# A split-precision attention kernel: the axes of its DRAM scratch for queries and keys are put in another order

## The chip, the cores and the metric

The kernel runs on the eight cores of one Trainium2 chip. Each core computes one batch element of eight, from the same weights, and the cores don't exchange data. The metric is the device time of the slowest core, in microseconds; the kernel before takes 269.29 us (median of 3 runs, 269.16 to 269.3). In a core, TensorE (PE) multiplies matrices, VectorE (DVE), ScalarE (ACT) and GpSimd (POOL) do the rest, and SyncE (SP) issues most transfers. Sixteen DMA engines carry the transfers.

## The reference, cut to what matters

One layer: differential attention with a residual and a layer norm, then a soft mixture of 8 experts with a residual and a layer norm. The change touches the way of the queries and keys from their projection to the scores:

```
Q, K = proj(Wq), proj(Wk)                 # 16 heads; a head has 2 branches of 16 channels
Q1, Q2 = split(Q, 2);  K1, K2 = split(K, 2)
A1 = causal(Q1 @ K1.T / 4);  A2 = causal(Q2 @ K2.T / 4)      # 512 x 512 for each head
attn = softmax(A1) - lam * softmax(A2)
O = attn @ V                              # then rms norm by head, and Wo
```

All is float32, and the answer has to be close to float32. Queries and keys are therefore split into a rounded high part and the low rest, and a score is high*high + high*low + low*high in one matmul over a stack of rows.

## The kernel before, in words

**Projection and staging.** The 16 heads are worked on in HG = 4 head groups of GH = 4. For head group `hg`, PE multiplies once for the queries (b = 0) and once for the keys (b = 1): a PSUM tile of 128 rows (4 heads x 2 branches x 16 channels) by 512 tokens (steps Q0, Q1, Q2, QK). Number the eight tiles n = 2*hg + b. ACT rounds a tile into `stage[n % 2][:, 0]` (step QH, L756), DVE writes the rest into `stage[n % 2][:, 1]` (step QL, L950 or L953). SP stores both parts, 256 KB each, in the DRAM scratch `qk_scr` (L458).

**Stacks.** The scores need, for each of 4 heads and 2 branches, 48 rows on 48 partitions: for queries high, high, low, for keys high, low, high. `load_stack` (L434 to L449) reads them from the scratch: for each branch one load of 16 rows (one part, `HIGH`, 128 KB) and one of 32 rows (both parts, `BOTH`, 256 KB). A partition receives its row of all four heads, 4 x 512 tokens = 8 KB. So a head group has four stores (1 MB), and eight loads (1.5 MB, of which 1 MB in the four loads of both parts). There are two stack buffers, by `hg % 2`.

**What waits for what.** `ORDER` is one list of steps, written out ahead, and every engine goes through its own part of it in order. ACT's QH of tile n waits at L753 until both stores of tile n - 2 have landed (`stage_out`), because it writes into the same stage buffer. SP's loads of a head group wait for the stores of its two tiles (L436), and for groups 2 and 3 also for the scores that read the stack buffer last (L439). PE's first score matmul of a head group (L533) waits for its eight loads (L528). POOL's first split of the slot embeddings (L892) waits for all stores (L889), since its target lies over the stage buffers. The QH of tiles 4, 5, 6 and 7 stands in the work of heads 2, 3, 4 and 5, between ACT's softmax exponentials (L773), so ACT does no exponentials while it waits there.

**SP's order.** The stores of tiles 0 and 1; the loads of group 0; the stores of tiles 2 and 3; the loads of group 1; eight loads of constants and of the first expert's weights (0.5 + 0.5 + 0.125 + 1.0 + 1.0 + 1.0 MB and two small ones and one of 32 KB); the stores of tiles 4 and 5; the loads of group 2; the stores of tiles 6 and 7; the loads of group 3. The other experts' weights are issued after the last score (L474).

The shape of a transfer on its two sides, as the program has it (outermost first), is what the change touches:

```
store, SBUF side:   128 partitions x 512 tokens
store, DRAM side:   8 (head, branch) x 16 rows x 512 tokens
load,  both sides:  16 or 32 rows x 4 heads x 512 tokens
```

Of the kernel before, what the change touches and what calls it, by code (L numbers as in the profile page):

```python
# [19 lines left out]
F32 = mybir.dt.float32  # L20
# [6 lines left out]
NB, N, D = 8, 512, 256  # L27
H, DH, DV = 16, 16, 32
# [3 lines left out]
NT, DC, HG, HC = N // P, D // P, HD // P, HID // P  # L32
GH = H // HG
# [131 lines left out]
def layer(nc, t, out):  # L165
    ctx = ExitStack()
    with ctx:
# [3 lines left out]
        def place(name, shape, at, dt=F32):  # L171
            size = (2 if dt is BF16 else 4) * int(np.prod(shape[1:]))
            end = at + (size + 31) // 32 * 32
            assert end <= nc.sbuf_usable_end, (name, end)
            return nc.alloc_sbuf_tensor_at(name, shape, dt, offset=at), end
# [70 lines left out]
        a = base  # L246
        for k in range(AT_SLOTS - 3, AT_SLOTS):
            tensor, a = place(f"attn_t{k}", [P, PAIRS], a)
# [3 lines left out]
        slot_raw, a = place("slot_raw", [P, E, D], top[0] - 4 * PAIRS * (2 * (P_SLOTS - 1) + AT_SLOTS - 3))  # L252
        slot_n, a = place("slot_n", [P, E, D], a)
        slot_gamma, a = place("slot_gamma", [P, D], a)
        lam_in, a = place("lam_in", [P, 2, 2, H, DH], a)
        lam_dot, a = place("lam_dot", [P, 2, H], a)
# [63 lines left out]
        h_hi += [h_hi0, tensor]  # L320

        psum = ctx.enter_context(nc.psum_tensor("psum", [P, 8, 512], F32))
        qk_scr = nc.dram_tensor("qk_scr", [HG, 2, GH, 2, 2 * DH, N], F32).ap()

        s_bank = lambda n: psum[:, n % S_BANKS, :]
        t_bank = lambda n: psum[:, 4 + n % 2, :]
# [9 lines left out]
        def s_seq(h, u):  # L336
            return NU * h + u
# [88 lines left out]
        with nc.Block() as block:  # L426

            @block.sync
            def _(sp):
                sp.dma_start(w_qk[:, 0], t["w_qk"][:, 0]).then_inc(first_in, 16)  # L430
                sp.dma_start(w_qk[:, 1:], t["w_qk"][:, 1:]).then_inc(qk_in, 16)
                sp.dma_start(mask[:], t["mask"]).then_inc(mask_in, 16)

                def load_stack(hg, b):  # L434
                    n = 2 * hg + b
                    sp.wait_ge(stage_out[n % 2], 32 * (n // 2 + 1))  # L436
                    if hg >= 2:

                        sp.wait_ge(scores_ready, s_seq(GH * (hg - 1) - 1, NU - 1) + 1)  # L439
                    else:  # L440

                        sp.wait_ge(stacks_zero[b], hg + 1)
                    view = qk_scr[hg, b].rearrange("h m r n -> m r h n")
                    for m in range(2):
                        for k, parts in STACK_PARTS[b]:
                            rows = slice(64 * m + DH * k, 64 * m + DH * (k + parts.stop - parts.start))
                            stack = (q_stack[hg % 2][rows, m], k_stack[hg % 2][rows])[b]
                            sp.dma_start(stack.bitcast(F32), view[m, DH * parts.start:DH * parts.stop])\
                                .then_inc(stack_in[hg % 2], 16)  # L449

                for kind, a, b in ORDER:
                    if kind != "QL":
                        continue

                    n = 2 * a + b
                    for part, made in enumerate((qk_hi, staged)):
                        sp.wait_ge(made, n + 1)
                        sp.dma_start(qk_scr[a, b].rearrange("h m (l r) n -> l (h m) r n", l=2)[part],  # L458
                                     stage[n % 2][:, part, :].bitcast(F32)).then_inc(stage_out[n % 2], 16)
                    if b == 1:  # L460
                        for k in range(2):
                            load_stack(a, k)
                    if (a, b) == (1, 1):

                        for dst, name, s in ((w_o, "w_o", late_in), (rms_col, "rms_col", late_in),
                                             (head_mean, "head_mean", late_in), (x_res, "x", late_in),
                                             (gamma, "gamma", late_in), (b1_sb, "b1", b_in), (b2_sb, "b2", b_in)):
                            sp.dma_start(dst[:], t[name]).then_inc(s, 16)
                        for e in range(W_EARLY):
                            sp.dma_start(w1_sb[e][:], t["w1"][e]).then_inc(w_in[e], 16)  # L470
                            sp.dma_start(w2_sb[e][:], t["w2"][e]).then_inc(w_in[e], 16)


                sp.wait_ge(scores_ready, NU * H)  # L474
                for e in range(W_EARLY, E):
                    if e == W_EARLY + W_STACKS:

                        sp.wait_ge(sl_ready, 2 * DC)
                    if e >= W_SLOTS:
                        sp.wait_ge(eo_ready, e - W_SLOTS + 1)  # L480
                    sp.dma_start(w1_sb[e % W_SLOTS][:], t["w1"][e]).then_inc(w_in[e], 16)
                    sp.dma_start(w2_sb[e % W_SLOTS][:], t["w2"][e]).then_inc(w_in[e], 16)
                for qt in range(NT):
                    sp.wait_ge(ln_done, qt + 1)
                    sp.dma_start(out[P * qt:P * qt + P, :], x_res[:, qt, :]).then_inc(out_stored, 16)
                sp.wait_ge(out_stored, 16 * NT)
# [708 lines left out]
def build_program(nc, shapes):  # L1195
    t = {k: nc.dram_tensor("in_" + k, shape, F32, kind="ExternalInput").ap() for k, shape in shapes.items()}
    out = nc.dram_tensor("out", (N, D), F32, kind="ExternalOutput").ap()
    layer(nc, t, out)
# [12 lines left out]
```

## Time and profile before

| | |
|---|---|
| time, median of 3 | 269.29 us |
| the profiled execution | 269.57 us, of which 267.8 us are the span from the first to the last instruction of the slowest core (core 5) |
| spans of the eight cores | 264.1 to 267.8 us |
| busy, share of the span | PE 85%, DVE 73%, ACT 59%, POOL 28% |
| moved by DMA | 34.27 MB in 10966 packets; 8640 of them are under 8 KB, 2624 under 2 KB |
| first score matmul | 33.49 us after the start |
| last score matmul | 135.88 us |

The engines' rows of the page show four stages: projection and staging to 33 us, the 16 heads to about 140 us, the output projection and the slot logits to about 185 us, and the experts. The chain of waits is the sequence of work and waits that ended last. A window of the trace gives the busy time of each engine in a stretch, PE's granted clock (1.00 is 2.4 GHz, 0.50 is 1.2 GHz), the mean share of time that the 16 DMA engines were busy, and what they moved. This share counts the time of a packet from its start to its end, packets overlap a little, and so a full load reads 1.00 to 1.10.

### The profile page before, as it was taken

The numbers are of one execution on the slowest core, as the hardware profiler recorded it, in microseconds if no ns is written. First come the engines' busy times: TensorE is split into PE (matmuls) and PEld (weight loads), VectorE is DVE, ScalarE is ACT, GpSimd is POOL, SyncE is SP. The second block draws the span as 40 slices with busy tenths as digits, with TensorE's granted clock in tenths as the row PEclk, the third lists the DMA queues.
The fourth block names the chain that finished last, engine by engine and source line by source line (L and its number), as shares of the span: only waits on it lengthen the run. The fifth ranks groups of instructions, "written<-read, shape, count | busy, mean of one in ns | idle before, by whom it ended". The sixth has DMA issues, their size and how long they took to land.

```text
span 267.8 us, 4390 instructions; the slowest of 8 cores (264.1 to 267.8 us)
## 1 busy us (share of the span) xinstructions
PE 226.6 (85%) x1560; PEld 182.6 (68%) x1560; DVE 196.8 (73%) x410; ACT 158.1 (59%) x446; POOL 73.8 (28%) x97
## 2 busy tenths in 40 slices
PE   0896488995989887987999877998999799999990
PEld 0752256773766666665678665777999799899990
DVE  2164468882687888899784457785799999999955
ACT  1103367782798878787875214784856399795100
POOL 5018001110122323842265128000000029094003
PEclk9998956998699999999999997999999999999996
DMA  6979779996950930000049950000049798000002
GB/s 171 306 225 187 126 202 156 315 346 196 169 173 7 175 61 2 1 1 2 0 143 310 306 188 1 0 0 2 0 130 302 214 308 296 11 0 0 2 1 78
DMA packets 10966, 34.27 MB, mean 128 GB/s; under 512 B 1600, under 2 KB 2624, under 8 KB 8640
## 3 DMA queue, kind: packets, MB, share of 16 engines
q1 hardware_dynamic: 10080, 31.17, 43.7%
q10 hardware_dynamic: 864, 2.82, 3.2%
q8 instruction: 12, 0.20, 0.3%
q14 instruction: 10, 0.08, 0.1%
HBM read 29.26 MB, written 4.72 MB: 127 GB/s over the span
## 4 chain that ended last, share of the span: by engine, by line
PE 39%; DVE 30%; DMA 15%; ACT 10%; issue 3%; POOL 2%; SPq 0%; POOLq 0%; DVEq 0%; ACTq 0%
DMA qk_scr<-stage 9%; PE psum L558 8%; ACT prob L773 6%; DVE w_lo L1120 5%; PE psum L533 4%; PE psum L506 4%; DMA k_stack<-qk_scr 3%; PE psum L579 3%; DVE h_hi L1112 3%; DVE max_run L1124 3%; DVE h_lo L1113 2%; DMA x_t<-in_x_t 2%; DVE neg_max L994 2%; DVE logits L1143 2%; PE psum L614 2%
## 5 line engine op out<-in xcount | busy, mean ns | idle before, releaser
L773 ACT ACTIVATE prob<-psum,neg_max 128x512 f32<-128x512 f32 (+3 forms) x128 | 66.6, 538 | 19.3 <-DVE neg_max L994 12.9
L533 PE MATMUL psum<-k_stack,q_stack 128*128 128x512 f32 (+3 forms) x128 | 42.3, 405 | 14.8 <-ACT prob L773 12.6
L994 DVE TENSOR_REDUCE neg_max<-psum 128x1 f32<-128x384 f32 (+1 forms) x96 | 44.1, 500 | 6.3 <-PE psum L543 5.5
L558 PE MATMUL psum<-ident,prob 128*128 128x128 f32 x320 | 43.2, 276 | 0.0
L533 PEld LDWEIGHTS psum<-k_stack,q_stack 128*128 128x128 f32 x128 | 23.0, 208 | 27.9 <-ACT prob L773 22.8
L873 POOL TENSOR_TENSOR prob<-prob,weight 128x128 f32<-128x128 f32 (+1 forms) x32 | 15.9, 517 | 79.5 <-DVE weight L1009 79.5
L558 PEld LDWEIGHTS psum<-ident,prob 128*128 128x128 f32 x320 | 36.2, 143 | 0.8 <-issue 0.4
L689 PE MATMUL psum<-slots_t,w 128*128 128x128 f32 x256 | 30.0, 275 | 0.9 <-ACT slots_t L817 0.9
L689 PEld LDWEIGHTS psum<-slots_t,w 128*128 128x128 f32 x256 | 29.3, 192 | 1.2 <-issue 1.1
L773 ACT ACTIVATION_READ_ACCUMULATOR prob<-psum,neg_max 128x1 f32 x128 | 27.5, 215 | 0.0
L506 PE MATMUL psum<-x_t,w_qk 128*128 128x256 f32 x64 | 21.0, 456 | 7.4 <-DMA x_t<-in_x_t 7.4
L543 PE MATMUL psum<-mask_b,ident_b 128*128 128x256 bf16 (+1 forms) x80 | 22.5, 281 | 0.0
L845 ACT ACTIVATE w_hi<-w 128x1024 fp32r<-128x1024 f32 x16 | 16.1, 1058 | 9.6 <-PE psum L702 7.4
L1120 DVE TENSOR_TENSOR w_lo<-w,w_hi 128x1024 fp32r<-128x1024 f32 x16 | 21.4, 1380 | 0.2 <-ACT w_hi L845 0.2
L827 ACT ACTIVATE h_sb<-psum,b_sb 128x128 f32<-128x128 f32 x64 | 17.9, 374 | 5.5 <-PE psum L689 5.5
L700 PE MATMUL psum<-w_hi,h_hi 128*128 128x256 f32 x64 | 18.8, 293 | 0.7 <-DVE h_lo L1113 0.6
L506 PEld LDWEIGHTS psum<-x_t,w_qk 128*128 128x128 f32 x64 | 13.4, 235 | 8.6 <-DMA x_t<-in_x_t 7.4
L781 ACT ACTIVATE attn_t<-psum 128x512 f32<-128x512 f32 (+1 forms) x33 | 16.5, 502 | 3.3 <-PE psum L558 3.3
L701 PE MATMUL psum<-w_lo,h_hi 128*128 128x256 f32 x64 | 18.1, 283 | 0.0
L702 PE MATMUL psum<-w_hi,h_lo 128*128 128x256 f32 x64 | 18.1, 282 | 0.0
L756 ACT ACTIVATE stage<-psum 128x512 fp32r<-128x512 f32 x8 | 4.8, 604 | 22.1 <-DMA qk_scr<-stage 13.2
L1000 DVE COPY attn_t<-psum 128x512 f32<-128x512 f32 x15 | 10.3, 686 | 9.4 <-PE psum L558 9.4
(139 smaller groups left out, 461.1 us busy)
## 6 DMA issues: line engine op xcount, KB each, us to landing
w<-in_w SPq DMA_DIRECT2D x16, 1024.0 KB, 9.2
qk_scr<-stage SPq DMA_DIRECT2D x16, 256.0 KB
q_stack<-qk_scr SPq DMA_DIRECT2D x8, 256.0 KB, 5.6
k_stack<-qk_scr SPq DMA_DIRECT2D x8, 256.0 KB, 7.0
slot_raw<-in_slot ACTq DMA_DIRECT2D x1, 1024.0 KB, 12.1
q_stack<-qk_scr SPq DMA_DIRECT2D x8, 128.0 KB, 4.6
k_stack<-qk_scr SPq DMA_DIRECT2D x8, 128.0 KB, 7.5
b_sb<-in_b SPq DMA_DIRECT2D x1, 1024.0 KB, 12.3
```

The source lines that it names most:

```text
L506: last = mm(misc_bank(n)[:, cols], w_qk[:, a, b, c, :], x_t[:, c, cols], start=c == 0, stop=c == DC - 1)
L533: mm(s_bank(n)[:, col:col + KEYS[qt]], q_stack[hg % 2][:, branch, a % GH, P * qt:P * qt + P], k_stack[hg % 2][:, a % GH, 0:KEYS[qt]], star ...
L543: mm(out, ident_b[:], mask_b[:, 0:blocks, :], start=False, stop=True, skip_group_check=True)\
L558: last = mm(t_bank(n)[:, col + P * (qt - j):col + P * (qt - j) + P], prob[a % P_SLOTS][:, branch, P_COL[qt] + P * j:P_COL[qt] + P * j + P] ...
L689: last = mm(h_bank(n)[:, S * q:S * q + S], w1_sb[k][:, c, P * hc:P * hc + P], slots_t[:, c, S * e:S * e + S], start=c == 0, stop=c == DC - 1)
L700: mm(eo_bank(e), hi, w2_hi[e % 2][:, hc, :], start=hc == 0, stop=False)
L701: mm(eo_bank(e), hi, w2_lo[k][:, hc, :], start=False, stop=False)
L702: last = mm(eo_bank(e), lo, w2_hi[e % 2][:, hc, :], start=False, stop=hc == HC - 1)
L773: last = ac(prob[a % P_SLOTS][:, branch, P_COL[qt]:P_COL[qt] + KEYS[qt]], s_bank(n)[:, col:col + KEYS[qt]], ACT.Exp, scale=-1.0, bias=neg_ ...
L827: last = ac(h_sb[e % 2][:, hc, :], h_bank(n)[:, S * q:S * q + S], ACT.Gelu, bias=b1_sb[:, e, hc:hc + 1])
L994: last = v.tensor_reduce(neg_max[:, a, branch, qt:qt + 1], s_bank(n)[:, col:col + KEYS[qt]], AX.X, ALU.min)
L1120: v.tensor_tensor(w2_lo[e % W_SLOTS][:, 4 * k:4 * k + 4, :], w2, w2_hi[e % 2][:, 4 * k:4 * k + 4, :].bitcast(F32), ALU.subtract).then_inc( ...
```

## The change

The scratch has the same elements in another order. Its axes were (group, query or key, head, branch, part and row, token); they become (group, query or key, part, branch, row, head, token). A stack row of four heads, four runs of 2 KB before, lies in one run of 8 KB after. The store of a part writes heads, then (branch, row) pairs, then tokens. The load takes `view[m, parts]`, whose axes are part, row, head, token; where both parts are loaded, the part axis has length 2, and its step (2 x 16 rows) isn't that of 16 rows, so that the two axes are not one. Numbers of transfers, their bytes, their order and all waits stay.

```
-        qk_scr = nc.dram_tensor("qk_scr", [HG, 2, GH, 2, 2 * DH, N], F32).ap()
+        qk_scr = nc.dram_tensor("qk_scr", [HG, 2, 2, 2, DH, GH, N], F32).ap()
...
-                    view = qk_scr[hg, b].rearrange("h m r n -> m r h n")
+                    view = qk_scr[hg, b].rearrange("l m r h n -> m l r h n")
...
-                            sp.dma_start(stack.bitcast(F32), view[m, DH * parts.start:DH * parts.stop])\
+                            sp.dma_start(stack.bitcast(F32), view[m, parts])\
...
-                        sp.dma_start(qk_scr[a, b].rearrange("h m (l r) n -> l (h m) r n", l=2)[part],
+                        sp.dma_start(qk_scr[a, b, part].rearrange("m r h n -> h (m r) n"),
```

The shapes after, outermost first:

```
store, SBUF side:            128 partitions x 512 tokens
store, DRAM side:            4 heads x 32 (branch, row) x 512 tokens
load of one part, DRAM side: 16 rows x 2048
load of both, DRAM side:     2 parts x 16 rows x 2048
load, SBUF side:             16 or 32 partitions x 2048
```

## Rows read from the trace of the kernel before

**Rows 1.** The page, part 4: the chain that ended last, by line.
```profile
DMA qk_scr<-stage 9%; PE psum L558 8%; ACT prob L773 6%; DVE w_lo L1120 5%; PE psum L533 4%; PE psum L506 4%; DMA k_stack<-qk_scr 3%; PE psum L579 3%; DVE h_hi L1112 3%; DVE max_run L1124 3%; DVE h_lo L1113 2%; DMA x_t<-in_x_t 2%; DVE neg_max L994 2%; DVE logits L1143 2%; PE psum L614 2%
```

**Rows 2.** The chain in order of time, 0 to 65 us: start, length, what.
```profile
14.25 8.89 DMA qk_scr<-stage
...
24.44 9.01 DMA k_stack<-qk_scr
...
48.64 15.58 DMA qk_scr<-stage
```

**Rows 3.** SP's issues, 10 to 70 us: start, length, line, what, count.
```profile
11.74 3.36 SPq L458 DMA_DIRECT2D qk_scr<-stage  x4
18.62 1.88 SPq L448 DMA_DIRECT2D q_stack<-qk_scr  x4
23.15 1.71 SPq L448 DMA_DIRECT2D k_stack<-qk_scr  x4
...
47.86 7.78 SPq L458 DMA_DIRECT2D qk_scr<-stage  x4
64.23 1.74 SPq L448 DMA_DIRECT2D q_stack<-qk_scr  x4
```

**Rows 4.** Windows: length, busy of PE, PEld, DVE, ACT, POOL, PEclk, DMA share, GB/s.
```profile
32.00:36.00 4.00, 2.32 (x11) 1.59 (x12) 1.91 (x5) 1.61 (x4) 0.00 (x0) 0.84 0.52 187
60.00:64.00 4.00, 2.47 (x21) 2.02 (x19) 0.00 (x0) 0.19 (x2) 0.00 (x0) 1.00 0.54 208
50.00:57.00 7.00, 6.82 (x45) 4.91 (x44) 6.01 (x16) 6.01 (x24) 1.54 (x4) 1.00 1.04 414
22.00:30.00 8.00, 3.95 (x7) 1.51 (x8) 5.54 (x11) 2.66 (x5) 3.99 (x2) 0.79 1.05 144
65.00:74.00 9.00, 8.32 (x36) 6.40 (x37) 6.71 (x17) 6.05 (x21) 1.45 (x4) 0.62 1.01 176
```

**Rows 5.** DMA issues: size of one, median us from issue to landing.
```profile
w<-in_w SPq DMA_DIRECT2D x16, 1024.0 KB, 9.2
...
k_stack<-qk_scr SPq DMA_DIRECT2D x8, 256.0 KB, 7.0
...
out<-x_res SPq DMA_DIRECT2D x4, 128.0 KB, 2.5
```

**Rows 6.** The instructions at qk_scr: count, ns of one (least/median/most).
```profile
L458 SPq DMA_DIRECT2D qk_scr<-stage x16: 570/586/853, 11.7 to 73.2; - x16
L448 SPq DMA_DIRECT2D k_stack<-qk_scr x16: 303/426/432, 23.2 to 90.2; - x16
```

**Rows 7.** PE's timeline, L533: the first score matmul of heads 0, 4, 5, 6, 8, 12.
```profile
33.49 0.49 PE L533 MATMUL psum<-k_stack,q_stack 128*128 128x512 f32 x1 [1.85 <-DMA k_stack<-qk_scr]
...
55.70 0.58 PE L533 MATMUL psum<-k_stack,q_stack 128*128 128x512 f32 x1
...
65.56 0.80 PE L533 MATMUL psum<-k_stack,q_stack 128*128 128x512 f32 x1 [3.09 <-ACT prob L773]
...
74.27 0.48 PE L533 MATMUL psum<-k_stack,q_stack 128*128 128x512 f32 x1
...
86.88 0.48 PE L533 MATMUL psum<-k_stack,q_stack 128*128 128x512 f32 x1
...
111.66 0.47 PE L533 MATMUL psum<-k_stack,q_stack 128*128 128x512 f32 x1
```

**Rows 8.** ACT's timeline, L756: the rounding of tiles 4, 6 and 7.
```profile
47.23 0.60 ACT L756 ACTIVATE stage<-psum 128x512 fp32r<-128x512 f32 x1 [1.23 <-PE psum L506]
...
64.24 0.60 ACT L756 ACTIVATE stage<-psum 128x512 fp32r<-128x512 f32 x1 [4.04 <-DMA qk_scr<-stage]
71.82 0.60 ACT L756 ACTIVATE stage<-psum 128x512 fp32r<-128x512 f32 x1 [1.05 <-PE psum L506]
```

**Rows 9.** POOL's timeline: the first split piece, and the scaling behind it.
```profile
86.07 0.61 POOL L892 CAST sn_hi<-sn_t 128x512 fp32r<-128x512 f32 x1
91.37 0.97 POOL L873 TENSOR_TENSOR prob<-prob,weight 128x128 f32<-128x128 f32 x2 [4.69 <-DVE weight L1009]
```

## The prediction

> **What bounds the kernel now.** I read the chain of waits first, by line and then in order of time. A tenth of the span hangs on the scratch [rows 1], in two places: the start, where stores and loads lead to the first score matmul [rows 2, 7], and a stretch of 15.58 us from 48.64, in which ACT at last stands idle for 4.04 us, until the stores of tile 4 have landed at 64.2 [rows 2, 8]. PE then starts head 5 after 3.09 us of idle time, and in the nine microseconds behind it its granted clock is 0.62 on average, mostly the 1.2 GHz level [rows 4, 7]. Later head groups find their stacks ready. So the round trip through DRAM has little slack: what makes it slower shows at once.
>
> Next I read SP's issues and the windows, to see what a store and a load cost on the DMA engines. Two kinds of stretch stand out [rows 4]. Where only stores are left (32 to 36, 60 to 64) the share is 0.52 to 0.54 and 187 to 208 GB/s move: as if eight of sixteen engines worked, at 23 to 26 GB/s each. Where the constants and weights load (50 to 57), all sixteen are busy, at 414/16 = 25.9 GB/s each. A store's DRAM side begins with an axis of 8, a weight load with 128 partitions. Where the stack loads run (22 to 30, 65 to 74) the share is full, but only 144 to 176 GB/s move, 9 to 11 per engine; their outermost axis is 16 or 32. So the trace reads as if the outermost axis of the two sides sets how many engines a transfer gets. A store also takes 586 ns to issue, a load 426 [rows 6].
>
> The stretch of 60 to 64 shows the queue's order too: tiles 4 and 5 were issued from 47.86 on [rows 3], and half of the engines still carry 1 MB of stores when the other half has finished the weights ahead of them. Each engine works its own share off in order of issue.
>
> **The change part by part.** *Issue and bytes:* nothing is added; 16 stores and 32 loads as before.
>
> *Stores.* The outermost DRAM axis becomes 4. No row shows a transfer with 4 or 2 there. Bounds: it keeps 8 engines (cost 0), or it gets 4. I take 4, as the store rows are the nearest, and 25.5 GB/s per engine, out of their 23.4 to 26. Two tiles (1 MB) then hold four engines for 10.3 us instead of eight for 5.1 (256 KB / 4 / 25.5 = 2.57 us a store).
>
> *Loads of one part.* Outermost 16 as before; the runs are 8 KB. Between the present rate of 10 GB/s per engine (0.82 us) and the weights' rate (0.32 us) I take 0.82, the rate of stack loads [rows 4].
>
> *Loads of both parts.* The outermost DRAM axis is the part, of length 2; it was 32 rows. Bounds: 16 engines at the weights' rate, 0.63 us (a gain: 256 KB at 144 to 176 GB/s take 1.5 to 1.8 now); two engines at the stack loads' 10 GB/s, 13.1 us; two at 25.5, 5.14 us. I take the last: run length and rate are those of the weights, and 51 GB/s in all stays far below the 144 that these partitions take now. Four of them and four small ones make 4 x 5.14 + 4 x 0.82 = 23.9 us for a head group, where the 9.01 us of the chain stand now [rows 2].
>
> If the four store engines include the two load engines, all this stands in one queue: 10.3 + 23.9 = 34.2 us for each head group, 137 us in all, about what the whole attention takes. That I assume. The Trainium skill, DMA: Bandwidth & Descriptors, "Why a DMA increments its semaphore by 16 and not by 1", says that a transfer issued by SP runs on the largest number up to 16 that divides both sides' slowest axis of more than one element, and on the lowest-numbered engines. By that it is 8 now, which the share of 0.52 to 0.54 bears out, and 4 and 2 after; had the trace shown a full share during stores, I would have dropped it, and the sum would go the way of the second rival.
>
> **The sum**, along that queue. A transfer lands about 2 us after its last byte (a 128 KB output store takes 2.5 us [rows 5], of which 0.3 are its transfer at 414 GB/s).
> - Tiles 0 and 1 landed at 18.62 and 23.15, as the loads' issues show [rows 3]. Stores now 2.6 and 5.1 longer: 21.2 and 28.3; the engines are free at 26.3.
> - Group 0's loads end at 50.2 and land at 52.2. Head 0 starts at 52.2 instead of 33.49: +18.7.
> - Tiles 2 and 3 are staged long before: engines free at 60.5. Group 1's loads end at 84.4, land at 86.4. Head 4 could start at 52.2 + 22.2 = 74.4 [rows 7]; it starts at 86.4: +30.7.
> - Constants, 4.36 MB over 16 engines at 25.9: 10.5 us, to 94.9. Tile 4 lands at 94.9 + 5.1 + 2 = 102.0, tile 5 at 107.2. ACT gets to tile 6 some 4.5 us into head 4, at 91, and waits, with the exponentials of heads 4 and 5 behind it, so that PE gets no free score banks. Head 5 starts 37.8 later than before, at 103.4, as the rounding does (102.0 for 64.2). Tile 7's rounding (6.3 into head 5 [rows 7, 8], 109.7) finds tile 5 landed.
> - Group 2's loads follow tile 5 at 105.2, end at 129.1, land at 131.1. Head 8 could start at 103.4 + 21.3 = 124.7; it starts at 131.1: +44.2.
> - Tiles 6 and 7 end at 139.4, group 3's loads at 163.3, landed 165.3. Head 12 could start at 131.1 + 24.8 = 155.9, or some 6 later, since POOL waits for tile 7 (141.4) ahead of the scaling that it did at 91.4, 4.5 into head 8 [rows 9]. It starts at 165.3: +53.6.
>
> From head 12 on nothing uses the scratch. One thing more: after each long wait PE ran at its lower level, and head 5 took 8.7 us instead of the 6.3 of its neighbours [rows 7]. Of the new waits only the last one has that on the path, +2.3; behind the others the next load hides it. Span 267.8 + 53.6 + 2.3 = 323.7, with the 1.8 around it 325.5. The profiled execution is 0.3 above the median: **325 us**.
>
> **The rivals.**
> - *Only the stores lose engines.* Loads of both parts spread over 16 rows, as they do now. For it: the rows inside a part are 16. Against it: the part axis lies outside. Then the start is 5.1 later, and tile 4, behind two pairs of stores and its own, lands 5.1 + 5.1 + 2.6 = 12.8 later, which is head 5's delay; group 2 is loaded in time. 282 us.
> - *Longer runs win (the other side).* The layout doesn't set the number of engines, and 8 KB runs load at the weights' 414 GB/s: 1.5 MB in 3.8 us instead of 9. For it: the stack loads with 2 KB runs are the slowest stretches. Against it: stores with 2 KB runs reach 26 GB/s per engine, so the run length isn't what holds the loads; all sixteen write 16 or 32 partitions. At the start the 1.85 us of PE's idle time would go (33.49 - 1.85 = 31.6 is when PE's earlier work ends), at head 5 the 3.09 and the slow clock's 2.3, as 10 us less would stand ahead of tile 4: 262 us. It decides if stores stay at 8 engines.
> - *Hidden.* Layout doesn't matter for engines, and loads stay held by their few partitions: 269 us.
> - *Worse.* Two engines load at the stack loads' 10 GB/s: 4 x 8 us more for each of four groups, some 450 us.
>
> **How the numbers follow.** My case 0.86, stores alone 0.05, longer runs 0.04, hidden 0.02, worse 0.03. In my case the queue from 26.3 to 163.3 is 4 x 23.9 + 3 x 10.3 + 10.5 = 137. At 25.9 GB/s, with small loads at that rate, it is 127; at the stores' lowest 23.4, 149; the other waits' slow clock can add 2 x 2.3, and a shorter landing or faster lone engines may take another 10 to 15 off. So 300 to 350, which holds 0.93 of it, 0.80 of all. This kernel's measurement tells no less than 0.2% from no change. Faster 0.04 (longer runs), same 0.02 (hidden), slower 0.94.
>
> **What would show it.** The windows with stores alone would have a share near 0.25 and 100 GB/s, those with loads of both parts 0.12 and 50 GB/s; a 256 KB stack load would land some 15 to 25 us after its issue instead of 7. Issues of these loads would take as long as the stores' [rows 6]. PE's first matmul of heads 0, 4, 8 and 12 would wait for k_stack, and ACT at tile 6 for the stores. Packets fall by 2304, as 3072 of 2 KB become 768. Wrong it would be if loads kept the full share; or if they ran on two engines other than the stores', as then stores and loads would overlap and the time fall towards 300.

## The result and the profile after

The changed kernel takes 325.79 us (median of 4 executions) against 269.3 us in the same comparison: a ratio of 1.2091, 95% interval 1.2065 to 1.2116. It is slower by 56.5 us. The profiled execution took 326.47 us; its slowest core (core 7) has a span of 324.7.

The page of the changed kernel, the line on packets and the chain that ended last, by engine and by line:

```profile
DMA packets 8374, 34.27 MB, mean 106 GB/s; under 512 B 1312, under 2 KB 2336, under 8 KB 5280
...
DMA 28%; PE 27%; DVE 19%; SPq 19%; ACT 4%; issue 2%; POOL 1%; POOLq 0%; DVEq 0%; ACTq 0%
DMA qk_scr<-stage 19%; SPq L458 10%; DMA k_stack<-qk_scr 6%; SPq L468 5%; PE psum L558 5%; DVE w_lo L1120 4%; DMA w_qk<-in_w_qk 2%; DVE h_hi L1112 2%; DVE max_run L1124 2%; PE psum L533 2%; PE psum L506 2%; DVE h_lo L1113 2%; PE psum L579 2%; SPq L448 2%; DVE logits L1143 2%
```

The scratch's share of the chain was a tenth [rows 1] and is now some two fifths, if SP's stretched issues (L458, L468, L448) are counted in. The same bytes move in fewer and longer packets.

Windows of the changed kernel, in the columns of [rows 4]: a stretch in which almost only stores move (22 to 25), and the loads of group 3 alone (150 to 165).

```profile
22.00:25.00 3.00, 0.00 (x0) 0.00 (x0) 0.27 (x1) 0.60 (x1) 3.00 (x2) 1.00 0.26 102
...
150.00:165.00 15.00, 12.50 (x107) 9.25 (x105) 11.83 (x28) 9.73 (x35) 7.33 (x7) 1.00 0.13 55
```

Stores now have a share of 0.26 and 102 GB/s, where they had 0.52 to 0.54 and 187 to 208 [rows 4]: four engines for eight. Loads of both parts have 0.13 and 55 GB/s: two for sixteen. Per engine that is 25 to 28 GB/s in both.

SP's issues of the changed kernel, as [rows 3]:

```profile
13.05 3.63 SPq L458 DMA_DIRECT2D qk_scr<-stage  x4
24.10 2.28 SPq L448 DMA_DIRECT2D q_stack<-qk_scr  x4
29.42 2.26 SPq L448 DMA_DIRECT2D k_stack<-qk_scr  x4
31.73 19.22 SPq L458 DMA_DIRECT2D qk_scr<-stage  x4
56.87 2.21 SPq L448 DMA_DIRECT2D q_stack<-qk_scr  x4
62.00 2.25 SPq L448 DMA_DIRECT2D k_stack<-qk_scr  x4
...
111.54 2.25 SPq L448 DMA_DIRECT2D k_stack<-qk_scr  x4
...
144.67 2.25 SPq L448 DMA_DIRECT2D k_stack<-qk_scr  x4
```

PE's first score matmul of heads 0, 4, 5, 8 and 12, as [rows 7]:

```profile
51.84 0.79 PE L533 MATMUL psum<-k_stack,q_stack 128*128 128x512 f32 x1 [14.19 <-DMA k_stack<-qk_scr]
...
91.08 0.79 PE L533 MATMUL psum<-k_stack,q_stack 128*128 128x512 f32 x1 [16.00 <-DMA k_stack<-qk_scr]
...
107.74 0.79 PE L533 MATMUL psum<-k_stack,q_stack 128*128 128x512 f32 x1 [8.98 <-ACT prob L773]
...
134.12 0.79 PE L533 MATMUL psum<-k_stack,q_stack 128*128 128x512 f32 x1 [5.75 <-DMA k_stack<-qk_scr]
...
167.08 0.79 PE L533 MATMUL psum<-k_stack,q_stack 128*128 128x512 f32 x1 [3.01 <-DMA k_stack<-qk_scr]
```

Every head group now begins with a wait for its stack; before, only the first did [rows 7]. ACT's rounding of tile 6 and POOL's first split piece, as [rows 8, 9], show the two other waits:

```profile
106.42 0.60 ACT L756 ACTIVATE stage<-psum 128x512 fp32r<-128x512 f32 x1 [10.96 <-DMA qk_scr<-stage]
```

```profile
144.76 0.61 POOL L892 CAST sn_hi<-sn_t 128x512 fp32r<-128x512 f32 x1 [17.40 <-issue]
145.45 0.97 POOL L873 TENSOR_TENSOR prob<-prob,weight 128x128 f32<-128x128 f32 x2
```

From head 12 to the end it is 324.7 - 167.08 = 157.6 us, where it was 267.8 - 111.66 = 156.1: the loss is made ahead of head 12, and behind it is 1.5 us, which head 12 itself takes more (7.88 for 6.42 us to the start of head 13) at a lower granted clock (0.61 on average).

In the first runs with late constants (below), and in some other executions, some cores had a lower clock than the rest; where a run has no ratio or a wide one, the verdict rests on the positions in its profile.

### The profile page after: what moved, and what is told of

Same layout as the page of the kernel before. It is cut to its first block, busy times and chain, and to the rows that moved or that the text cites. A ratio compares the mean times of both kernels' runs of the same rounds, so it can differ in the third digit from the quotient of the medians.

```text
span 324.7 us, 4390 instructions; the slowest of 8 cores (320.9 to 324.7 us)
## 1 busy us (share of the span) xinstructions
PE 235.1 (72%) x1560; PEld 189.3 (58%) x1560; DVE 195.8 (60%) x410; ACT 158.8 (49%) x446; POOL 73.8 (23%) x97
## 2 busy tenths in 40 slices
DMA packets 8374, 34.27 MB, mean 106 GB/s; under 512 B 1312, under 2 KB 2336, under 8 KB 5280
## 4 chain that ended last, share of the span: by engine, by line
DMA 28%; PE 27%; DVE 19%; SPq 19%; ACT 4%; issue 2%; POOL 1%; POOLq 0%; DVEq 0%; ACTq 0%
DMA qk_scr<-stage 19%; SPq L458 10%; DMA k_stack<-qk_scr 6%; SPq L468 5%; PE psum L558 5%; DVE w_lo L1120 4%; DMA w_qk<-in_w_qk 2%; DVE h_hi L1112 2%; DVE max_run L1124 2%; PE psum L533 2%; PE psum L506 2%; DVE h_lo L1113 2%; PE psum L579 2%; SPq L448 2%; DVE logits L1143 2%
## 5 line engine op out<-in xcount | busy, mean ns | idle before, releaser
L533 PE MATMUL psum<-k_stack,q_stack 128*128 128x512 f32 (+3 forms) x128 | 44.9, 428 | 57.3 <-DMA k_stack<-qk_scr 39.0
L533 PEld LDWEIGHTS psum<-k_stack,q_stack 128*128 128x128 f32 x128 | 24.9, 223 | 69.3 <-DMA k_stack<-qk_scr 40.1
L558 PE MATMUL psum<-ident,prob 128*128 128x128 f32 x320 | 47.0, 292 | 2.3 <-POOL prob L873 2.3
L558 PEld LDWEIGHTS psum<-ident,prob 128*128 128x128 f32 x320 | 39.4, 152 | 3.2 <-issue 2.9
L689 PEld LDWEIGHTS psum<-slots_t,w 128*128 128x128 f32 x256 | 29.3, 192 | 1.2 <-issue 1.2
L543 PE MATMUL psum<-mask_b,ident_b 128*128 128x256 bf16 (+1 forms) x80 | 23.5, 293 | 0.0
L756 ACT ACTIVATE stage<-psum 128x512 fp32r<-128x512 f32 x8 | 4.8, 604 | 34.3 <-DMA qk_scr<-stage 24.7
L950 DVE SCALAR_TENSOR_TENSOR stage<-psum,stage 128x512 fp32r<-128x512 f32 x4 | 2.8, 691 | 29.8 <-ACT stage L756 29.8
L1000 DVE COPY attn_t<-psum 128x512 f32<-128x512 f32 x15 | 10.3, 686 | 16.1 <-PE psum L558 16.1
```

What stands on the lines that cost most here:

```text
L533: mm(s_bank(n)[:, col:col + KEYS[qt]], q_stack[hg % 2][:, branch, a % GH, P * qt:P * qt + P], k_stack[hg % 2][:, a % GH, 0:KEYS[qt]], star ...
L543: mm(out, ident_b[:], mask_b[:, 0:blocks, :], start=False, stop=True, skip_group_check=True)\
L558: last = mm(t_bank(n)[:, col + P * (qt - j):col + P * (qt - j) + P], prob[a % P_SLOTS][:, branch, P_COL[qt] + P * j:P_COL[qt] + P * j + P] ...
L689: last = mm(h_bank(n)[:, S * q:S * q + S], w1_sb[k][:, c, P * hc:P * hc + P], slots_t[:, c, S * e:S * e + S], start=c == 0, stop=c == DC - 1)
```

## The experiments

**Loads of one part only.** The new layout; each load of both parts becomes two.

```
-                        for k, parts in STACK_PARTS[b]:
+                        for k, part in enumerate(((0, 0, 1), (0, 1, 0))[b]):
...
-                            sp.dma_start(stack.bitcast(F32), view[m, parts])\
+                            sp.dma_start(stack.bitcast(F32), view[m, part])\
```

> The new layout as it is, but each load of both parts is made as two loads of one part (16 rows each), so 48 loads instead of 32; addresses, bytes and order stay. Theory 1 (the outermost axis common to both sides sets the number of DMA engines): every load is back on 16 engines and a group's loads take about 9 us instead of 23; stores stay on 4 engines. That is the price of the rival 'only the stores lose engines': 282 us, 276 to 286. Theory 2 (the new order of addresses in DRAM is slow by itself): the time stays within 5 us of 325.8.

284.3 us, ratio 1.0523 (1.0461 to 1.0585), which on 269.3 is 283.4. The same addresses are read, in 48 transfers instead of 32, and 42 us are gone. That rules the order of addresses out as the cause of the slow loads, and it is the price that the rival "only the stores lose engines" had (282). In this run's profile the long wait that is left is ACT's at tile 6, for the stores:

```profile
77.95 0.60 ACT L756 ACTIVATE stage<-psum 128x512 fp32r<-128x512 f32 x1 [10.58 <-DMA qk_scr<-stage]
```

**Stores by head.** The loads as changed; each store becomes four of 32 rows.

```
+                        for h in range(GH):
+                            sp.dma_start(qk_scr[a, b, part].rearrange("m r h n -> h (m r) n")[h],
+                                         stage[n % 2][32 * h:32 * h + 32, part, :].bitcast(F32))\
```

> The new layout with loads as changed, but each store of a part is made as four stores, one for a head (32 rows of 2 KB, 64 KB each); addresses and bytes stay. Theory 1: stores run on 16 engines, two tiles take some 3 us instead of 10.3, limited by SP's issues (16 of 0.43 us); loads of both parts stay on 2 engines, 20.6 us for a group. The queue on engines 0 and 1 is then 4 x 23.9 + 3 x 2.6 + 10.5: some 25 to 30 us above before, 292 to 300 us. Theory 2: 320 to 330 us.

305.85 us in its fastest execution, with no ratio: 20 below the changed kernel, on the side of theory 1, but 6 above its range. The profile shows where: with group 1's loads issued up to 54.1 us, head 4 starts at 81.28, 29.3 after the k loads' first issue at 51.94; in groups 2 and 3 that is 23.8 and 24.3. Group 1's loads are the ones with constants behind them. The run "late constants" below was made for that.

**Both.** All transfers on 16 engines, new layout.

> Both of the former: stores by head, loads of 16 rows; the new layout with all transfers on 16 engines. Theory 1 with loads held by their 16 partitions (144 to 176 GB/s): about the time of before or up to 5 us under it, 264 to 270 us, as a pair of tiles is stored in 3 instead of 5.1 us. Theory 1 with loads made faster by 8 KB runs (414 GB/s): 260 to 264 us, and windows with loads alone show more than 250 GB/s. Theory 2: 320 or more.

272.47 us, ratio 1.0078 (1.0042 to 1.0114): nearly all of the loss is gone, but it is 0.8% above the kernel before and above the 264 to 270 us expected. Head 0 starts at 34.46 (33.49 before), and ACT still waits at tile 6. The window of group 0's loads, and that wait:

```profile
21.00:28.00 7.00, 4.33 (x10) 1.44 (x8) 4.91 (x6) 2.66 (x5) 5.62 (x3) 1.00 1.05 153
```

```profile
65.59 0.60 ACT L758 ACTIVATE stage<-psum 128x512 fp32r<-128x512 f32 x1 [3.12 <-DMA qk_scr<-stage]
```

Runs of 8 KB onto 16 partitions move 153 GB/s at a full share, no more than the 144 to 176 of 2 KB runs [rows 4], and far from the weights' 414. The rival "longer runs win" fell: run length is not what holds the stack loads.

**Stores in two.** Loads of 16 rows; a store becomes two of 64 partitions, with 2 heads outermost in DRAM.

> The loads of 16 rows, and each store of a part made as two stores, one for two heads (outermost axis 2 on the DRAM side, 64 partitions on the other). Theory 1: each runs on 2 engines, 256 KB take 5.14 us instead of 2.57, a pair of tiles 20.6 us: slower than with loads of 16 rows alone by 25 to 32 us, 302 to 315 us, and windows with stores alone show a share of 0.13 and 50 GB/s. A rival by which it is the size or the number of the transfers that counts, or in which more transfers in flight are faster: not slower than with loads of 16 rows alone.

Ratio 1.1791 (1.1633 to 1.1949), 317.5 us on 269.3: 34 above the run with whole stores, where theory 1 had 25 to 32 (302 to 315 us). Halving a transfer made it slower, as theory 1 has it, because its outermost axis was halved too; by the size or the number of transfers it would not have been. A window with its stores alone, from 25 to 30 us, has the 0.13 and 50 GB/s expected:

```profile
25.00:30.00 5.00, 0.00 (x0) 0.00 (x0) 0.00 (x0) 0.00 (x0) 2.79 (x2) 0.83 0.13 52
```

**A count that shows the number of engines.** The pages of seven kernels say how many packets are under 512 B. If a transfer leaves one small packet on each engine it runs on, the kernel before has 16 x 8 for its stores and 32 x 16 for its loads, and 960 are left for all else. With that one number the others follow: the changed kernel 960 + 16 x 4 + 16 x 16 + 16 x 2 = 1312; loads of one part 960 + 64 + 48 x 16 = 1792; stores by head 960 + 64 x 16 + 288 = 2272; both 2752; stores in two 960 + 32 x 2 + 768 = 1792; one-run stores (below) 960 + 16 x 16 + 768 = 1984. The pages, in the order before, loads of one part, stores by head, both, stores in two, one-run stores:

```profile
DMA packets 10966, 34.27 MB, mean 128 GB/s; under 512 B 1600, under 2 KB 2624, under 8 KB 8640
```

```profile
DMA packets 8854, 34.27 MB, mean 121 GB/s; under 512 B 1792, under 2 KB 2816, under 8 KB 5760
```

```profile
DMA packets 9334, 34.27 MB, mean 113 GB/s; under 512 B 2272, under 2 KB 3296, under 8 KB 6240
```

```profile
DMA packets 9814, 34.27 MB, mean 127 GB/s; under 512 B 2752, under 2 KB 3776, under 8 KB 6720
```

```profile
DMA packets 8854, 34.27 MB, mean 109 GB/s; under 512 B 1792, under 2 KB 2816, under 8 KB 5760
```

```profile
DMA packets 9046, 34.27 MB, mean 129 GB/s; under 512 B 1984, under 2 KB 3008, under 8 KB 5952
```

All agree to the packet, with 2, 4, 8 and 16 engines. The Trainium skill, DMA: Bandwidth & Descriptors, "Why a DMA increments its semaphore by 16 and not by 1", says that each engine taking part ends its share with a write of one to the semaphore, and that their number is the largest up to 16 that divides the slowest axes of both sides. These counts agree with that.

**Late constants.** The changed kernel, four of the early constants (3.18 million bytes, which the expectations call 3.03 MB) behind the loads of group 3; the other five (1.18 million) stay.

```
-                                             (gamma, "gamma", late_in), (b1_sb, "b1", b_in), (b2_sb, "b2", b_in)):
+                                             (gamma, "gamma", late_in)):
+                    if (a, b) == (HG - 1, 1):
+                        for dst, name, s in ((b1_sb, "b1", b_in), (b2_sb, "b2", b_in)):
```

> The changed kernel, but four of the eight early constant loads (3.03 MB: both biases of the experts and the first expert's two weights) are issued behind the loads of group 3; the other five rows, 1.1 MB, stay. In the profile of the changed kernel group 1's loads landed at 91.1, 4.7 us later than my sum had them, while the constants were in flight. Theory Q (one queue by engine, the constants only stand behind group 1's loads): head 4 starts at 91 as before, tile 4 lands 7.7 us earlier, the time falls by 7.7 us less what other waits take, 316 to 320 us. Theory S (the constants share the two engines with the loads ahead of them): head 4 starts at 86 to 88, and the time falls by the same 7 to 8 us or some 2 more. Theory N (constants have no part): 325.8 us.

Ratio 1.1737, but 1.1469 to 1.2005 wide, so its positions count. Head 4 starts at 87.29, as theory S has it and not theory Q (91), head 5 at 96.39, and group 3's loads are now the late ones.

**Constants behind the last score.** The same, but issued where no scratch transfer is in flight.

> The changed kernel with the four constant loads (3.03 MB) issued after the last score, ahead of the other experts' weights, where no store or load of the scratch is in flight. With them behind group 3's loads, group 1's loads landed 4 us earlier than in the changed kernel (86.9 for 91.1), and group 3's landed some 5.6 us later than their queue would have them (161.4; tile 7's stores landed at 133.3, and 22.5 us of loads and 2 us of landing make 155.8). Theory S (16-engine transfers issued behind a 2-engine load slow it): head 12 starts at 155 to 157, 312 to 315 us. Theory Q (constants only stand behind what was issued ahead of them): head 12 starts at 161 still, 317 to 319 us.

Ratio 1.1696 (1.1649 to 1.1742), 315.0 us on 269.3. Issue of group 3's k loads (SP) and start of head 12 (PE), first with the constants behind these loads, then without:

```profile
133.28 2.26 SPq L448 DMA_DIRECT2D k_stack<-qk_scr  x4
...
161.51 0.80 PE L536 MATMUL psum<-k_stack,q_stack 128*128 128x512 f32 x1 [7.95 <-DMA k_stack<-qk_scr]
```

```profile
134.84 2.26 SPq L448 DMA_DIRECT2D k_stack<-qk_scr  x4
...
157.30 0.80 PE L535 MATMUL psum<-k_stack,q_stack 128*128 128x512 f32 x1 [2.91 <-DMA k_stack<-qk_scr]
```

That is 28.2 and 22.5 us. In the changed kernel the same distance is 22.4 for group 0, 29.1 for group 1 (4.36 MB of constants behind it), 22.6 and 22.4 for groups 2 and 3; with 1.18 MB behind group 1 it is 25.2 in both runs here. All eight cores show it: for group 3, 28.0 to 28.5 us from tile 7's landing with the constants behind, 22.4 to 22.6 without. Theory S holds for constants: issued behind a group's loads, they slow these by 2.7 to 6.7 us for 1.2 to 4.4 MB.

They don't move ahead of time on the two engines, as tile 5 still lands 20.5 us behind head 4's start in the changed kernel, about the full 10.5 of the constants and 10.3 of four stores. What changes is the rate. The trace has the time at which each engine's share of a transfer landed. In the changed kernel the load of both parts that landed at 81.3 took 4.9 us, while only the loads were in flight; the one that landed at 90.3 took 8.4 us, while the other engines moved constants. The windows of the two:

```profile
76.40:81.30 4.90, 0.00 (x0) 0.00 (x0) 1.22 (x3) 1.88 (x9) 0.00 (x0) 0.63 0.13 54
82.00:90.40 8.40, 0.00 (x0) 0.00 (x0) 0.00 (x0) 0.00 (x0) 0.00 (x0) 0.50 0.98 239
```

The 8 KB packets took 311 ns in the first (median), 552 in the second, and 313 where the constants of the kernel before load alone (50 to 57 [rows 4]). So these loads and the constants slow each other. What they share isn't shown. Stores on sixteen engines don't do it: in the run "stores by head", group 0 and 2 have 1 MB of them behind their loads and take 24.6 and 23.8 us from the k loads' first issue, group 3 has none and takes 24.3.

**Two ways to the better kernel.** The kernel before with the four constants behind group 3's loads:

> The kernel before with the same four constant loads behind the loads of group 3. In it ACT stood idle for 4.04 us at tile 6, until the stores of tile 4 landed behind 4.4 MB of constants, and PE then ran head 5 at its lower clock. If the constants in that queue are the cause: ACT doesn't wait there, PE's 3.09 us and some 2.3 us of the slow clock go, 263 to 265 us. If the stores alone on eight engines are: within 1 us of before.

> The kernel before with the four constant loads behind the loads of group 3, timed in more rounds. The profile of the first look shows head 5 starting at 63.1 instead of 65.6, with no wait of ACT at tile 6, and head 8 at 82.6 instead of 86.9: 264 to 266 us, a ratio of 0.98 to 0.99. If the start (33.5) or a later stage takes it back: within 1 us of before.

And the new layout with loads of one part and with the projection's columns laid out so that a tile's rows come as branch, row, head; a store is then one run of 256 KB with 128 rows on both sides:

```
-    qk = np.stack([tiled(Wq.T), tiled(Wk.T)], axis=1).reshape(P, 2, DC, HG, P).transpose(0, 3, 1, 2, 4)
+    qk = np.stack([tiled(Wq.T), tiled(Wk.T)], axis=1).reshape(P, 2, DC, HG, GH, 2 * DH)
+    qk = qk.transpose(0, 3, 1, 2, 5, 4).reshape(P, HG, 2, DC, P)
...
+                        sp.dma_start(qk_scr[a, b, part].rearrange("m r h n -> (m r h) n"),
```

> The new layout, all loads of 16 rows, and the columns of the projection weights laid out so that the rows of a tile come in the order branch, row, head: a store of a part is then one contiguous 256 KB run with 128 rows on both sides. Theory 1: stores on 16 engines without extra issues, 1.3 us for a part; against the stores by head this saves 12 issues of 0.43 us for two tiles, at the start above all: 261 to 266 us. If the number of engines were not the point, it would be like the run with loads of 16 rows alone.

> The new layout with all transfers on 16 engines, stores in one run of 256 KB, loads of 16 rows, timed in more rounds. By its first look head 5 starts at 63.1, head 8 at 83.0: as fast as the kernel before with late constants, 264 to 266 us. If 8 KB runs were worth something beyond the wait at tile 6, it would be faster than that one.

Both together:

> The former with the four constant loads behind the loads of group 3. Both gains, of which the one at tile 6 is the same wait twice: 260 to 265 us, 0 to 3 below the better of the two alone.

> Both together, timed in more rounds: the same wait is removed twice, so within 1 us of the better of the two, 264 to 266 us.

The first runs of the three gave no ratio (medians 276.49, 277.07 and 276.37 us, beside 279.01 for the kernel before). In the second the ratios are 0.9927 (0.9893 to 0.9961) for the late constants, 0.9929 (0.9901 to 0.9958) for the one-run stores, and 0.9904 (0.9877 to 0.9931) for both, 267.33 us against 270.14. All three are 0.7 to 1.0% faster than the kernel before, and their intervals overlap: the same wait is removed each time. With both, ACT at tile 6 and PE at head 5:

```profile
61.02 0.65 ACT L759 ACTIVATE stage<-psum 128x512 fp32r<-128x512 f32 x1
```

```profile
63.10 0.58 PE L536 MATMUL psum<-k_stack,q_stack 128*128 128x512 f32 x1
```

No wait is left at either, where ACT had 4.04 us [rows 8] and PE 3.09 and a half clock [rows 7]. The gain is some 2 to 3 us, and not the 4 to 6 that all three expected (264 to 266 us): in these profiles head 12 starts 74.6 to 75.3 us behind head 0 instead of 78.2, and head 0 itself at 33.6 to 35.5 instead of 33.49. What moves that start was not taken apart; already SP's first store differs between profiled executions (11.74 in [rows 3], 13.05 in the changed kernel's).

## Why the prediction was right, point by point

| step | predicted, us | measured |
|---|---|---|
| tile 0 and tile 1 landed | 21.2 and 28.3 | 24.10 and 29.42 |
| head 0 starts | 52.2 | 51.84 |
| head 4 starts | 86.4 | 91.08 |
| tile 6 rounded | 102.0 | 106.42 |
| tile 5 landed | 107.2 | 111.54 |
| head 8 starts | 131.1 | 134.12 |
| head 12 starts | 165.3 | 167.08 |
| span | 323.7 | 324.7 |
| profiled execution | 325.5 | 326.47 |

The numbers of engines, the one queue and the order of the waits were right. The times of two steps missed, the rate of the loads and what the constants do to it, by up to 5 us, and partly cancelled.

*The number of engines.* Stores fell to 4, loads of both parts to 2, as taken from the axes. Shares of 0.26 and 0.13 and 102 and 55 GB/s are what was named (0.25 and 100, 0.12 and 50), and undoing one or the other took 42 or 20 of the 56.5 us away.

*One queue.* That the two engines are among the four was assumed and held: the stores of tiles 2 and 3, issued right behind group 0's loads, let tile 2 land only at 56.9, behind the last of these loads at 51.8; stores elsewhere would have landed by some 44. The trace's landings show it by shares: half of tile 2's stores landed from 36.7 to 43.5, the other half from 53.6 to 56.9.

*Tiles 0 and 1.* Tile 0 came 2.9 later than the sum had it. The first store was issued 1.3 later, which need not be of the change, as it differs between executions of the old layout too (11.74 and 13.01); the other 1.6 were not taken apart. Group 0's loads stand behind tile 1's stores anyway, and tile 1 was 1.1 late.

*The loads.* A group took 22.4 us from the last tile's landing to the first score, not 23.9. The step that missed is the time of a load of both parts with a small one. By the landings such a pair took 5.2 us on an engine (161.54 to 166.74 in group 3), where the sum had 5.14 + 0.82. Four pairs are then 3.0 us shorter than in the sum, and half of it came back, as some 1.5 of the 22.4 us lie outside the four pairs. Which of the two loads was put too long isn't settled: the small one's part reads 0.75 to 0.8 us in groups 0 and 3 and 0.2 to 0.4 in group 2. The window's 27.5 GB/s per engine, for the 25.5 of the sum, speaks for the large one. This term was too large in the three groups without constants behind them.

*The constants.* That each engine works its own share off in order of issue held: the first five constants have 16 shares each, of which 14 had landed by 75.4 and the last two only from 91.9 on, behind the last of group 1's loads at 91.0. What missed is the rate, which the sum took as one that the other engines' work doesn't touch: group 1's loads took 29.1, not 23.9, with the constants behind them, shown by moving these. So 5.2 too little there and 1.5 too much in the other three groups; with the later start of 1.1 that makes the 1.8 by which head 12 was off. The nearness of 325 to 325.8 is in part luck, as these two nearly cancelled.

*The waits.* ACT waited 10.96 us at tile 6, tile 7's rounding (113.07) didn't wait, and POOL waited 17.4 us ahead of its scaling, hidden by head 12's wait for its stack (3.01 left): each as the sum had it. *The clock* cost head 12 some 1.5 us, not 2.3.

*Packets and issues.* Packets fell by 2592, not 2304: the 288 more are the small packets of engines that no longer take part, which I hadn't thought of. Loads of both parts do take longer to issue, but stores do so for another reason as well: 19.22 us for the four behind group 0's loads, for 3.63 at the start. I read this as a queue that takes no more while it is full; no run tests it. It changed nothing in the sum, as all of it stands in that queue anyway.

*The rivals.* "Only the stores" had its mechanism and its price right, as a part: 282 foreseen, 283.4 when made alone. "Longer runs" would have needed loads near 414 GB/s; with sixteen engines they got 153. "Worse" would have needed 10 GB/s per engine; they moved 27.5.

## What to carry to other kernels

In these runs the outermost axes of a transfer's two sides decided how many DMA engines it got; a reordered scratch can make runs longer and yet move a short axis (heads, parts) to the outside of one side, and the other side's 128 rows don't help. Look at the DMA share of a stretch in which only that transfer is in flight, or count the small packets, before believing in bandwidth. And look at what stands between a store and the load that waits for it: constants that aren't needed yet cost the kernel before 0.7% (ratio 0.9927 without them there).

## What the runs showed of the hardware that had not been expected

- Each transfer leaves one packet under 512 B per engine that it uses; the counts of seven kernels follow from that exactly.
- An engine moves much the same whether two (27.5 GB/s each, loads of both parts), four (25.5, stores), eight (23 to 26, stores) or sixteen (25.9, weights and constants) work. Stack loads on all sixteen are the exception, at 9 to 11.
- Loads onto 16 or 32 partitions at a full share move 144 to 176 GB/s with 2 KB runs and 153 with 8 KB runs.
- A 2-engine load gets slower (22.4 to 29.1 us for a group) when constants on sixteen engines are issued behind it, and these get slower too (8 KB packets of 552 ns for 313). Stores on sixteen engines behind it don't do that. The resource that loads and constants compete for stays open.
- A store's issue takes 327 ns (median) where both sides have 128 rows (first run of the one-run stores, below; 376 in the second), and 586 in the kernel before [rows 6].

```profile
L458 SPq DMA_DIRECT2D qk_scr<-stage x16: 319/327/457, 12.0 to 70.5; - x16
```
